# Reordered half-steps and smaller expert groups in a fused attention and routed expert kernel

## What was changed

The half-step of every stage of a token pair is now named in one table, and both contexts of a pair stand in one half-step. On TensorE, key products and query transposes stand ahead of the projection; the other engines' lists are reordered too. Expert phases start at half-steps 69, 87, 97 and 106 and have their own spacing, lags and group sizes of 3, 3, 2 and 2; writes of the output have lags of their own. Three PSUM banks are taken in turn from expert tile 12 on. The filling matmuls (`keep_warm`) at three places are 3, 6 and 3 in place of 8, 5 and 7. The tables are made in fewer VectorE steps, with a rounding term added by TensorE to the counts. The diff, cut to its core:

```diff
+LAGS = {
+    "even_context": 1, "odd_context": 1, "division": 2, "addition": 3, "statistics": 5, "deviations": 6,
+    "normalise": 7, "transposes": 9, "save": 9, "scores": 11, "route": 12, "rank": 13, "place": 14,
+    "scatter": 15, "count": 15, "tables": 16,
+}
+def step_slot(step, p):
+    return pair_slot(p) + LAGS[step]
 def ctx_slot(t):
-    return pair_slot(t // 2) + (1 if t % 2 == 0 else 3)
+    return step_slot("odd_context" if t % 2 else "even_context", t // 2)
...
+THREE_BANKS = 12
 GROUP = 4
...
-EARLY_SLOT = 72
-PACED = 12
...
+WARM = [3, 6, 3]
+WEIGHT_SLOTS = [42, 46]
...
+PHASE_SLOT = [69, 87, 97, 106]
+PHASE_STEP = [2, 1, 2, 2]
+PHASE_GROUP = [3, 3, 2, 2]
+SAVE, PRODUCT, BIAS = [1, 1, 0, 0], [3, 2, 1, 5], [4, 2, 5, 3]
+STATS, DEVIATION, NORM = [7, 4, 5, 3], [1, 2, 1, 3], [1, 1, 3, 0]
+EXPERT_PHASE = [k for k, count in enumerate(ROW_TILES) for _ in range(count)]
 def c_slot(n):
-    return EARLY_SLOT + 2 * n if n < PACED else EARLY_SLOT + 2 * PACED + n - PACED
+    k = EXPERT_PHASE[n]
+    return PHASE_SLOT[k] + int(PHASE_STEP[k] * (n - PHASE_FIRST[k]))
...
+EXPERT_GROUPS = [min(PHASE_GROUP[k], count - i) for k, count in enumerate(ROW_TILES)
+                 for i in range(0, count, PHASE_GROUP[k])]
...
+def group_index(n):
+    return max(g for g in range(len(EXPERT_GROUPS)) if EXPERT_GROUP_FIRST[g] <= n)
 def group_of(n):
-    return range(n - n % GROUP, min(n - n % GROUP + GROUP, EXPERT_TILES))
+    g = group_index(n)
+    return range(EXPERT_GROUP_FIRST[g], EXPERT_GROUP_FIRST[g] + EXPERT_GROUPS[g])
...
-NORM_SLOTS = []
-for _n in range(EXPERT_TILES):
...
-    NORM_SLOTS.append(max([_slot] + [other + 1 for other in NORM_SLOTS[-1:]]))
+def expert_slot(lags, n):
+    return c_slot(n) + lags[EXPERT_PHASE[n]]
+def deviation_slot(n):
+    return expert_slot(STATS, group_of(n)[-1]) + DEVIATION[EXPERT_PHASE[n]]
 def norm_slot(n):
-    return NORM_SLOTS[n]
+    return deviation_slot(n) + NORM[EXPERT_PHASE[n]] + n - group_of(n)[0]
+OUT_LAG = [2, 0, 1, 0]
+def out_slot(n):
+    return norm_slot(n) + OUT_LAG[EXPERT_PHASE[n]]
...
-        assert first + count <= (cut * P - X * (P - P // P) + X - 1) // P
+        assert first + count <= (cut * P - X * (P - 1) + P - 1) // P
...
         def f_bank(n):
-            return n % 2 if n < PHASE_FIRST[-1] else (0, 1, 3)[n % 3]
+            return n % 2 if n < THREE_BANKS else (0, 1, 3)[n % 3]
         def xsT_bank(n):
-            return (2, 7)[n % 2] if n < PHASE_FIRST[-1] else (2, 7, 4)[n % 3]
+            return (2, 7)[n % 2] if n < THREE_BANKS else (2, 7, 4)[n % 3]
...
                 for n in range(first_n, first_n + count):
-                    if n % GROUP == 0:
+                    i = (n - first_n) % GROUP
+                    if i == 0:
                         start = loaded_rows(row_tab, n, GROUP)
                     if n == first_n:
                         sp.wait_ge(rows_stored[k], 16 * (CUTS[k] - (CUTS[k - 1] if k else 0)))
                         if last:
                             sp.wait_ge(pads_stored, 16 * X)
                             sp.wait_ge(fill_stored, 16)
-                    if n >= XS_RING and n % GROUP == 0:
-
-                        sp.wait_ge(xs_id_saved, n // GROUP - XS_RING // GROUP + 1)
-                    sp.dma_start(xs[:, n % XS_RING, :], rows[bass.ds(start[n % GROUP], P), :]
+                    if n >= XS_RING:
+                        sp.wait_ge(xs_id_saved, group_index(n - XS_RING) + 1)
+                    sp.dma_start(xs[:, n % XS_RING, :], rows[bass.ds(start[i], P), :]
                                  ).then_inc(xs_loaded[n % XS_RING], 16)
...
             for S in range(SLOTS):
+                if S in WEIGHT_SLOTS:
+                    expert_weights(WEIGHT_SLOTS.index(S))
+                for t in scatters.get(S, ()):
+                    scatter_x1(t)
+                for n in outs_c.get(S, ()):
+                    scatter_out(n)
                 for t in fronts.get(S - 3, ()):
                     sum_keys(t)
-                if S in (36, 38):
-                    expert_weights((S - 36) // 2)
-                for t in scatters.get(S, ()):
-                    scatter_x1(t)
-                for n in norms_c.get(S, ()):
-                    scatter_out(n)
...
-                    act.copy(xs_id[:, group_cols(n)],
+                    wrap = last_n - last_n % XS_RING
+                    if first_n < wrap:
+                        act.copy(xs_id[:, first_n:wrap], xs[:, first_n % XS_RING:XS_RING, E].bitcast(I32))
+                        first_n = wrap
+                    act.copy(xs_id[:, first_n:last_n + 1],
                              xs[:, first_n % XS_RING:last_n % XS_RING + 1, E].bitcast(I32)).then_inc(xs_id_saved, 1)
...
-                for p in pairs.get(S - 7, ()):
-                    deviations(p)
-                for t in fronts.get(S - 1, ()):
-                    scale_keys(t)
-                for t in fronts.get(S - 3, ()):
-                    save_eT(t)
-                for p in pairs.get(S - 10, ()):
+                for p in saves.get(S, ()):
                     save_x1T(p)
                 for b in kvs.get(S + 1, ()):
                     save_gT(b)
-                for p in pairs.get(S - 8, ()):
-                    normalise(2 * p)
-                    normalise(2 * p + 1)
-                for t in fronts.get(S, ()):
-                    key_exponents(t)
-                    query_exponents(t)
-                for n in tiles_c.get(S - 1, ()):
+                for t in fronts.get(S - 1, ()):
+                    scale_keys(t)
+                for p in pair_deviations.get(S, ()):
+                    deviations(p)
+                for n in saves_c.get(S, ()):
                     save_xsT(n)
-                for n in tiles_c.get(S - 5, ()):
+                for n in deviations_c.get(S, ()):
                     if ends_group(n):
                         expert_deviations(n)
                 for n in norms_c.get(S, ()):
                     normalise_expert(n)
-
+                for t in fronts.get(S - 3, ()):
+                    save_eT(t)
+                for t in fronts.get(S, ()):
+                    key_exponents(t)
+                    query_exponents(t)
+                for p in normals.get(S, ()):
+                    normalise(2 * p)
+                    normalise(2 * p + 1)
...
-                    dve.tensor_copy(pad_tab[:, :], count_ps).then_inc(pads_ready, 1)
-                step(dve.tensor_scalar(count_i[:, :], count_ps, float(P - 1 if last else 0), None, ALU.add))
+                    dve.tensor_scalar(pad_tab[:, :], count_ps, (P - 1) / 2, None, ALU.subtract).then_inc(pads_ready, 1)
+                dve.tensor_scalar(tiles[:, 1:1 + X], count_ps, 1.0 / P, WHOLE, ALU.mult, ALU.add).then_inc(count_read, 1)
+                yield
+                dve.wait_ge(count_read, k + 1)
+                step(dve.scalar_tensor_tensor(out=avail[:, :], in0=tiles[:, 1:1 + X], scalar=WHOLE,
+                                              in1=taken[:, 0:X], op0=ALU.subtract, op1=ALU.subtract))
...
+                step(dve.tensor_tensor_scan(tile_end[:, 1:1 + X], ones_x[:, :], avail[:, :], 0.0, ALU.mult, ALU.add))
+                step(dve.scalar_tensor_tensor(out=behind[:, :], in0=tiles[:, :], scalar=WHOLE, in1=taken[:, :],
+                                              op0=ALU.subtract, op1=ALU.subtract))
...
             routing, table, word = iter(()), iter(()), None
             for S in range(SLOTS):
-                for g in groups.get(S - 12, ()):
-                    routing = route(g)
-                for g in groups.get(S - 14, ()):
+                if S in tables_at:
+                    for _ in table:
+                        pass
+                    table = tables(tables_at[S])
+                next(routing, None)
+                for b in kvs.get(S - 1, ()):
+                    key_values(b)
+                for g in places.get(S, ()):
+                    for _ in routing:
+                        pass
                     routing = place(g)
-                if S - 16 in cut_at:
-                    table = tables(cut_at[S - 16])
-
...
-                for b in kvs.get(S - 1, ()):
-                    key_values(b)
-                for p in pairs.get(S - 4, ()):
-                    denominators(p)
-                next(routing, None)
-                for p in pairs.get(S - 4, ()):
+                for p in divisions.get(S, ()):
                     divide(p)
-                next(routing, None)
                 next(table, None)
...
-                next(table, None)
                 next(routing, None)
                 for t in fronts.get(S, ()):
                     if t:
                         maximum(t, 0)
                     maximum(t, 1)
+                for p in pair_stats.get(S, ()):
+                    statistics(2 * p)
+                    statistics(2 * p + 1)
+                next(table, None)
                 next(routing, None)
```

(147 more changed lines are left out.)

79 lines of the change are left out of this document (24 added, 55 removed).

## The program it belongs to

```python
def attn(x):                                    # no softmax over tokens
    q = softmax((x @ Wq.T + bq) @ Wfq.T + bfq)  # over all 256 elements
    k = softmax((x @ Wk.T + bk) @ Wfk.T + bfk)
    v = x @ Wv.T + bv
    q, k, v = split(q), split(k), split(v)      # 16 heads of 16
    scores = einsum('bhsd,bhtd->bhst', q, k)
    probs = scores / sum(scores, axis=-1)
    return merge(einsum('bhst,bhtd->bhsd', probs, v))

def ffn(x):                                     # one expert for each token
    idx = argmax(einsum('bsd,td->bst', x, sign(tile_sigs)))
    return (einsum('bsd,tde->bste', x, W) + b)[idx]

x = layernorm(x + attn(x))
x = layernorm(x + ffn(x))
```

## Where the time went without the edit

| what | value |
|---|---|
| time, median of 3 runs | 225.43 us (223.33 to 227.87) |
| profiled execution: its time, its span | 224.31 us, 222.6 us |
| granted TensorE clock, mean | 0.949 |
| PE busy | 187.2 us (84%) |
| PEld busy (weight loads, beside PE) | 155.4 us (70%) |
| DVE (VectorE) busy | 153.8 us (69%) |
| ACT (ScalarE) busy | 125.3 us (56%) |
| POOL (GpSimd) busy | 102.2 us (46%) |
| mean DMA rate | 128 GB/s |

### One profiled run, no edit

How to read it: one execution, slowest core, us unless ns; L and a number is a source line. 1 busy time by engine, 2 the same in 40 slices (tenths; PEclk the granted TensorE clock), 3 DMA queues, 4 the chain that set the end, 5 groups by cost and what they waited for, 6 DMA issues and landing times.

```text
span 222.6 us, 4562 instructions
## 1 busy us (share of the span) xinstructions
PE 187.2 (84%) x1088; PEld 155.4 (70%) x1088; DVE 153.8 (69%) x647; ACT 125.3 (56%) x353; POOL 102.2 (46%) x133
## 2 busy tenths in 40 slices
PE   7689999999998999999999987997876999993000
PEld 2567888888987888898989856974655768882000
DVE  0366665759879889779897895899878737775000
ACT  2014777647773777684766716346743657887200
POOL 6001222123246233765734416163677765777760
PEclk9789999999999999999999996999999999999555
DMA  4970529700460320621500245022748687732210
GB/s 103 367 240 4 184 56 361 248 0 3 145 235 0 105 86 6 237 97 49 170 24 26 76 107 186 3 99 66 225 141 273 218 239 222 217 109 77 84 43 0
DMA packets 21226, 28.56 MB, mean 128 GB/s; under 512 B 3118, under 2 KB 16943, under 8 KB 21073
## 3 DMA queue, kind: packets, MB, share of 16 engines
q1 hardware_dynamic: 17168, 19.34, 27.6%
q0 software_dynamic: 3456, 8.66, 10.7%
q10 hardware_dynamic: 576, 0.26, 0.7%
HBM read 18.52 MB, written 10.65 MB: 131 GB/s over the span
## 4 chain that ended last, share of the span: by engine, by line
PE 62%; DVE 15%; issue 5%; DMA 5%; POOL 3%; SPq 3%; ACT 2%; DVEq 1%; POOLq 1%; ACTq 0%
PE bank L990 20%; PE bank L1006 12%; PE bank L1117 6%; PE pair_banks L1040 6%; PE bank L1065 4%; POOL out L504 3%; PE bank L1030 3%; DMA w_raw<-in_WfkT 3%; PE pair_banks L1117 2%; PE bank L1050 2%; PE bank L967 2%; PE bank L1017 2%; DVE ctxn L717 2%; DVE yc L868 2%; PE bank L1104 1%
## 5 line engine op out<-in xcount | busy, mean ns | idle before, releaser
L990 PE MATMUL bank<-wkq,xTs 128*128 128x512 f32 (+1 forms) x198 | 52.7, 402 | 1.0 <-DVE bq_row L645 1.0
L504 POOL DMA_INDIRECT out<-o_sb,xs_id x39 | 37.9, 972 | 19.0 <-ACT o_sb L599 11.0
L495 POOL DMA_INDIRECT routed_rows<-x,row_of x32 | 32.8, 1025 | 20.7 <-DVE row_of L779 12.6
L488 POOL TENSOR_TENSOR esum<-esum,ekn 128x256 f32<-128x256 f32 x24 | 20.1, 840 | 48.1 <-ACT ekn L539 48.1
L567 ACT ACTIVATE ek<-neg_s,neg_max 128x256 f32<-128x256 f32 x32 | 16.3, 509 | 42.8 <-DVE neg_max L679 42.8
L990 PEld LDWEIGHTS bank<-wkq,xTs 128*128 128x128 f32 x198 | 34.5, 192 | 7.4 <-DVE bq_row L645 1.4
L1117 PE MATMUL bank<-w_sb,xsT 128*128 x128 | 34.3, 392 | 3.9 <-DVE yc L868 1.9
L1006 PE MATMUL bank<-ekn,x_sb 128*128 128x256 f32 x128 | 32.5, 380 | 0.3 <-ACT ekn L539 0.3
L1117 PEld LDWEIGHTS bank<-w_sb,xsT 128*128 128x128 f32 x128 | 22.4, 194 | 8.0 <-issue 5.9
L1006 PEld LDWEIGHTS bank<-ekn,x_sb 128*128 128x128 f32 x128 | 23.9, 189 | 4.9 <-issue 0.7
L599 ACT ACTIVATE o_sb<-yc,c_nmr,c_rstd 128x256 f32<-128x256 f32 x39 | 22.9, 597 | 2.6 <-DVE c_nmr L874 1.4
(11 more groups left out here) (124 smaller groups left out, 320.5 us busy)
## 6 DMA issues: line engine op xcount, KB each, us to landing
xs<-routed_rows SPq DMA_DIRECT2D x39, 132.0 KB, 2.2
xT_sb<-in_xT SPq DMA_DIRECT2D x8, 512.0 KB, 4.8
x_sb<-in_x SPq DMA_DIRECT2D x8, 512.0 KB, 4.8
w_sb<-in_W SPq DMA_DIRECT2D x2, 1024.0 KB, 9.0
routed_rows<-filler SPq DMA_DIRECT2D x8, 132.0 KB
bias_sb<-in_b SPq DMA_DIRECT2D x1, 1024.0 KB, 6.7
out<-o_sb,xs_id POOLq DMA_INDIRECT x39, 2.6
routed_rows<-x,row_of POOLq DMA_INDIRECT x32, 2.5
```

The lines of the kernel that those rows point to most:

```text
L488: pool.tensor_tensor(esum[:, b % 2, :], first_in, ekn[:, t % E_RING, :], ALU.add).then_inc(esum_ready, 1)
L495: pool.indirect_dma_start(out=rows, out_offset=bass.IndirectOffsetOnAxis(ap=row_of[:, t:t + 1], axis=0), in_=x1[:, t, :], in_offset=None, ...
L504: pool.indirect_dma_start(out=out, out_offset=bass.IndirectOffsetOnAxis(ap=xs_id[:, n:n + 1], axis=0), in_=o_sb[:, n % Y_RING, :], in_offs ...
L990: last = pe.matmul(proj_ps[t % 2][:, part, :], xTs[:, t % XT_RING, xi, c, :], wkq[:, wi, c, part, :], start=(xi + wi + c == 0), stop=((xi, ...
```

## Expected

The prediction took GpSimd, which issues every output write, to set the end. It summed 225.4 - 7 (earlier first write) + 2 (smaller groups) - 1 (tables and fillings) = 219.4 us, range 214.5 to 224.5 us.

## Measured

Run time went up by 1.4%.

The change made the kernel slower: 228.58 us (median of 20 executions, 225.22 to 232.02) against 224.77 us (20 executions, 221.87 to 227.87). The ratio of the changed kernel to the one before is 1.014, with a 95% interval of 1.011 to 1.018, so 3.2 us more. Executions over 1.5% above the fastest of their kernel are left out of the ratio, and the profiled one of the changed kernel, at 228.60 us, is among them, so its trace shows somewhat more than the ratio.

The account below looks back on a forecast made before the run.

Parts of the forecast that it names:

- if the last phase starts at 178.6 us as before: Start of the last expert phase: taken as unchanged at 178.6 us, so its first write could stand near 185 us.
- The 7 us by which the first write of the last phase was to come sooner: GpSimd's output writes: the last phase's first write near 185 us in place of 192.4 us, 7 us less.
- smaller groups cost ScalarE 2 us: ScalarE in the last phase: 5 more groups at an estimated 0.7 us each, 3.5 us, 2 us counted on the path.
- The gain of 1 us for shorter tables and fewer fillings: Table making and TensorE's filling matmuls: shorter tables and 8 fewer fillings together save 1 us.
- The front: TensorE in the front, 20.00 us busy of 20.00: products only reordered, none taken away, so 0 counted.
- The rival that was named: VectorE's last-token division and layernorm pushed back; last phase some 7 us later, time 226 us; within 2% had 0.33.

## Afterwards

### Why the prediction was wrong

It forecast 219.4 us, 5.3 us faster than the 224.77 us of the kernel before, and the change made it 1.4% slower, about 3.2 us. The main cause is that the new half-steps put four more expert tiles (15 products in place of 11, three of the four in this stage) ahead of the last counts of the routing, which the whole last phase waits for. The stage from the second last ranks to these counts grew from 11.4 to 16.3 us. Of these 4.9 us, 3.3 are left when TensorE is held at full clock by filling matmuls in its gaps, and 1.6 went with the lost clock. Moving tiles 8 to 15 alone, in the kernel before, puts three tiles more ahead of the counts, delays them by 2.8 us and costs 2.3% (1.3% to 3.3%).

Point by point:

- The step that failed is "if the last phase starts at 178.6 us as before". The prediction took the start of the last phase as given and reckoned from there. It started at 186.5 us: its first load came 4.0 us later (180.26 in place of 176.24), and TensorE took it up 3.8 us later still, since tiles 17 to 19 were being worked at half clock.
- The 7 us by which the first write of the last phase was to come sooner behind that start failed as well. The prediction named reasons for them (five writes of earlier tiles out of the way, groups of two, about three tiles earlier) but no sum; three tiles at its own 1.14 to 1.277 us each are under 4 us. From the first load to the first write it takes 14.25 us in place of 16.19, so 1.9 us of the 7 came. Counted from TensorE's first transposes it looks better, 8.1 us in place of 13.8, but that is mostly the late start itself: with the gaps filled TensorE began 6.5 us sooner, and the first write still came 14.11 us behind the load, 11.75 us behind the transposes. The writes of tiles 16 to 19 were not out of the way either: GpSimd waited 4.25 us for ScalarE ahead of them and issued them at 189.28 to 193.11 us, right ahead of the first one of the last phase at 194.51 us.
- That smaller groups cost ScalarE 2 us was right in size: the 19 writes of the last phase take 25.20 us in place of 22.98. The reason was only half seen. In the last phase of the changed kernel ScalarE also waits, seven times and 3.5 us in all from 190 to 212 us, for the shift of the group that it has just given its Ln and Exp:

```profile
200.17 0.30 ACT L661 ACTIVATE c_lnv<-c_mv,eps 128x2 f32<-128x2 f32 x1
200.50 0.20 ACT L663 ACTIVATE c_rstd<-c_lnv 128x2 f32<-128x2 f32 x1
201.75 1.09 ACT L670 ACTIVATE o_sb<-yc,c_nmr,c_rstd 128x256 f32<-128x256 f32 x2 [1.05 <-DVE c_nmr L934]
```

  In the kernel before there is none of these waits in that stretch, as the normalising of the group before stands in between (it waits 2.3 us for moments and 1.3 us for free buffers there). Groups, lags and banks were not tried one by one, so which of them makes the pace is argued, not shown; with the whole expert part put back the writes took 22.98 us again, and with only the token part put back 25.06.
- The gain of 1 us for shorter tables and fewer fillings is not to be seen: counts to load takes 10.58 us in place of 10.90. This stage is SyncE's padding stores and their landing, not the tables. With the old number of fillings put back the counts, the load and the writes stood at the same times behind the second last ranks, to 0.3 us.
- The front was counted as 0 and came out near it: 0.5 us ahead at the second last ranks.
- The rival that was named, that early expert tiles push back the routing of the last tokens so that the last phase starts some 7 us later and the time stays at 226 us, is what happened: the start came 7.8 us later. The outcome, 1.4% slower, lies in the class within 2%, which had a chance of 0.33 against 0.62 for faster. What the profile would have said for the rival: in the stage ahead of the last counts VectorE was busy 9.62 of 11.43 us and TensorE 9.21, so TensorE had 2.2 us idle, while three tiles more at 1.14 us each want 3.4 us.

By the traces the last write was forecast 6 us sooner and came 4.3 us later, 10.3 us apart: 5.0 us for the way to the first load (forecast 1 us sooner, measured 4.0 later), 5.1 us for the first write behind it, and 0.2 us for the pace of the writes.

The clock is the second cause. Filling the two gaps brought the time from 1.014 to 0.999 of before, about 3.3 us; counted from the second last ranks, in one trace each, the last write came 1.7 us sooner. The gap at 174 us stands in the wait behind the last counts, where TensorE waits for ScalarE's saving of tile 17, ScalarE for VectorE's moments, and these stand behind the last table. The gap at 152 us, which costs the first stretch, is TensorE waiting 1.64 us for the one-hot rows that VectorE makes for the second last ranks.

What stays open is whether a kernel with the new groups and lags, but 11 tiles ahead of the counts, would be faster than before. The one try at it, by half-steps alone, ran into other waits (3.5% slower).

### What to carry to other kernels

In this kernel, work that had filled a wait cost time once it stood ahead of what starts that wait. Before moving tiles earlier in the lists of in-order engines, look for the last thing that a later phase depends on, count what is put ahead of it, and check that the wait behind it stays covered, and that what is left for it is not listed behind a wait of another engine. A reckoning that starts from "this phase begins as before" must show that first, from the busy shares of the stage ahead of it.

### What the runs showed of the hardware

TensorE's clock did not fall at each gap of about the same length. In the changed kernel an idle gap of 1.64 us, ending at 153.4 us, with another of 0.63 us not far ahead of it (ending at 151.1 us), was followed by half clock from about 155 us on. A gap of 2.58 us ended at 176.8 us, and the clock was at half from about 175.5 us, inside the gap, to 189 us. The kernel before had a gap of 1.87 us ending at 171.1 us and stayed at full clock, as did the kernel with the old expert part through a wait of 2.37 us ahead of its last phase. In the kernel with the old token part four matmuls right behind a gap of 2.62 us still took 1.13 us, and only the next four took 2.07 us. In the changed kernel the first fall lasted some 7 us and the second some 13 us; six filling matmuls at the first gap and 14 around the second held both off.
